# Attention of layer 0: filler products out, heads innermost, output bias on GpSimd, output copy on ScalarE, loads in another order

**Trace summary.** The page is one execution under the profiler, slowest core; times in us unless marked ns, Lnnn a source line. Parts: engine busy times, 40 slices in busy tenths (PEclk is TensorE's granted clock), DMA queues, the critical chain, the costliest instruction groups (busy, mean ns, idle before and its releaser), DMA issues.

```text
span 1152.4 us, 24863 instructions
## 1 busy us (share of the span) xinstructions
PE 1004.8 (87%) x8940; PEld 816.0 (71%) x8940; DVE 769.5 (67%) x1735; ACT 632.4 (55%) x1462; POOL 627.7 (54%) x690
## 2 busy tenths in 40 slices
PE   1499999899999899978778989999999998838994
PEld 0377777677679899856566767677777776638994
DVE  2788888834327766846998879555555567926674
ACT  1444545542236566557665777665566556534663
POOL 0055556530777427248876767545544447663753
PEclk9989999999989999989999999999999999867998
DMA  7970000000123234211000000000050000021334
GB/s 228 312 210 1 1 1 2 1 1 1 51 81 109 63 85 109 74 36 28 18 13 2 2 2 2 1 1 1 1 165 1 2 1 1 2 61 48 91 107 135
DMA packets 79738, 59.16 MB, mean 51 GB/s; under 512 B 13667, under 2 KB 72419, under 8 KB 79428
## 3 DMA queue, kind: packets, MB, share of 16 engines
q1 hardware_dynamic: 73028, 44.03, 13.5%
q0 software_dynamic: 6592, 13.58, 3.8%
HBM read 35.76 MB, written 25.07 MB: 53 GB/s over the span
## 4 chain that ended last, share of the span: by engine, by line
PE 58%; issue 13%; POOL 11%; DVE 11%; ACT 4%; SPq 2%; DVEq 1%; DMA 1%; POOLq 0%; ACTq 0%
PE psS L1174 9%; POOL ring L853 6%; PE psT L1670 5%; PE psO L1184 5%; PE psO L1734 5%; PE psS L1726 5%; PE psS L1184 3%; PE psO L1685 3%; PE psS L1659 3%; PE psO L1114 3%; PE psS L1103 3%; PE psO L1692 2%; DVE mx L1920 2%; PE psO L1625 1%; DVE x L1955 1%
## 5 line engine op out<-in xcount | busy, mean ns | idle before, releaser
L2033 POOL TENSOR_TENSOR ring<-ring,mx 128x1024 f32<-128x1024 f32 x96 | 182.0, 1904 | 121.8 <-DVE mx L1920 121.1
L1815 ACT ACTIVATE pT<-psT 128x512 f32<-128x512 f32 x192 | 114.5, 596 | 145.8 <-PE psT L1670 145.6
L1227 ACT ACTIVATE pT<-psS,b1copy 128x128 f32<-128x128 f32 x496 | 141.4, 368 | 92.4 <-PE psS L1174 92.4
L1174 PE MATMUL psS<-ring 128*128 128x128 f32 x992 | 137.9, 285 | 15.4 <-DVE ring L1278 12.0
L1174 PEld LDWEIGHTS psS<-ring 128*128 128x128 f32 x992 | 126.3, 200 | 17.7 <-DVE ring L1278 9.7
L1912 DVE TENSOR_TENSOR ring<-psS,bias 128x1024 f32<-128x1024 f32 x96 | 112.9, 1218 | 34.0 <-PE psS L1659 33.5
L1670 PE MATMUL psT<-ident,ring 128*128 128x128 f32 x768 | 124.0, 285 | 11.0 <-ACT pT L1815 7.9
L853 POOL TENSOR_TENSOR ring<-ring,rden 128x1024 f32<-128x1024 f32 x32 | 75.4, 2356 | 102.1 <-DVE rden L793 102.1
L1670 PEld LDWEIGHTS psT<-ident,ring 128*128 128x128 f32 x768 | 87.3, 144 | 51.9 <-issue 34.9
L1920 DVE TENSOR_REDUCE mx<-ring 128x16 f32<-128x1024 f32 x96 | 112.1, 1209 | 0.0
L1368 POOL DMA_INDIRECT xrows<-sorted_y,rows x64 | 61.9, 967 | 68.4 <-DMA sorted_y<-pT 35.7
(11 more groups left out here) (276 smaller groups left out, 2248.0 us busy)
## 6 DMA issues: line engine op xcount, KB each, us to landing
w<-w_dram SPq DMA_DIRECT2D x34, 256.0 KB, 6.1
sorted_x<-late SPq DMA_DIRECT2D x20, 256.0 KB, 3.8
ring<-sorted_x SPq DMA_DIRECT2D x20, 256.0 KB, 3.0
sorted_y<-pT SPq DMA_DIRECT2D x18, 256.0 KB, 2.4
sorted_z<-blank_dram SPq DMA_DIRECT2D x2, 1584.0 KB, 9.7
ring<-sorted_z SPq DMA_DIRECT2D x12, 256.0 KB
xrows<-token_y SPq DMA_DIRECT2D x8, 256.0 KB, 3.8
ctxz<-ctxz_dram SPq DMA_DIRECT2D x1, 1056.0 KB, 12.1
```

The source lines that it names most:

```text
L1174: mm = nc.tensor.matmul(psS[:, j % 2, f * P:(f + 1) * P], wcopy[:, j % 4, 0, f, :], xgT[:, s, t * P:(t + 1) * P], start=True, stop=True)
L1227: op = nc.scalar.activation(hs[:, j % 2, f, :], psS[:, j % 2, f * P:(f + 1) * P], func, bias=b1copy[:, j % 4, f:f + 1])
L1815: nc.scalar.activation(pT[:, u % 2, 4 * h:4 * h + 4, :].rearrange("p a q -> p (a q)"), psT[:, :], ACT.Exp).then_inc(s_pT, 1)
L2033: nc.gpsimd.tensor_tensor(rows_, rows_, mx[:, u % 4, 0:NH].rearrange("p h -> p h ()").broadcast_to([P, NH, SK]), ALU.subtract).then_inc(s_ ...
```

**Timings so far.**

| | us |
|---|---|
| median of three runs (1153.96 to 1156.45) | 1155.69 |
| the profiled execution | 1154.23 |
| its span | 1152.4 |

**Computes.**

```
x = x + jnp.tanh(g_xattn[0]) * _L0_xattn_ref(_layernorm(x, axis=-1), ctx_1024, ctx_1024, ...)

Q = query @ Wq_w.T + Wq_b
K = key @ Wk_w.T + Wk_b
V = value @ Wv_w.T + Wv_b
energy = jnp.einsum('bhqd,bhkd->bhqk', Qh, Kh) * scale
attn = jax.nn.softmax(energy, axis=1)
out = jnp.einsum('bhqk,bhkd->bhqd', attn, Vh)
return out @ Wo_w.T + Wo_b
```

**Modification.** Six edits, all for layer 0. (1) `keep_clock` and its calls go. (2) The output bias is no longer a product: `first_bias` on GpSimd adds the gated bias to x, chunk by chunk, once the chunk has been normalised. (3) The probabilities are laid out with eight heads innermost: the subtraction writes that order in two instructions, the sum over heads becomes one reduction, GpSimd's factor is repeated over eight neighbours, and the turn reads every eighth column; the host reorders the query and key weights to match. (4) `output` moves from VectorE to ScalarE, after the second copy of a round. (5) The loads are sorted: ident, x in two halves, the weights of layer 0, and ctxz after the small ones; each engine waits for what it needs. (6) The first norm is written out without loops and writes to `xrows`, so VectorE normalises all chunks without waiting for the turns; the first scores come after the second chunk.

```diff
-            sp_.dma_start(x[:], ins["x"].rearrange("(t p) d -> p t d", p=P)).then_inc(ld["x"], 16)
-            sp_.dma_start(ctxz[:], ins["ctxz"]).then_inc(ld["ctx"], 16)
-            sp_.dma_start(ident[:], ins["ident"]).then_inc(ld["const"], 16)
-            sp_.dma_start(hmask[:], ins["hmask"]).then_inc(ld["const"], 16)
-            sp_.dma_start(iota8[:], ins["iota8"].partition_broadcast(P)).then_inc(ld["const"], 16)
-            for l in range(LAYERS):
-                sp_.dma_start(wat[:, l], ins["wat"][l].rearrange("w i o -> i w o")).then_inc(ld["attw"], 16)
-            sp_.dma_start(bqk[:], ins["bqk"]).then_inc(ld["attw"], 16)
+            sp_.dma_start(ident[:], ins["ident"]).then_inc(ld["first"], 16)
+            for h in range(2):
+                sp_.dma_start(x[:, h * HT:(h + 1) * HT, :], ins["x"][h * HT * P:(h + 1) * HT * P].rearrange("(t p) d -> p t d", p=P)).then_inc(ld[f"x{h}"], 16)
+            sp_.dma_start(wat[:, 0], ins["wat"][0].rearrange("w i o -> i w o")).then_inc(ld["att0"], 16)
+            sp_.dma_start(hmask[:], ins["hmask"]).then_inc(ld["first"], 16)
+            sp_.dma_start(bqk[:], ins["bqk"]).then_inc(ld["att0"], 16)
             sp_.wait_ge(s_setup, 2)
             for h in range(2):
                 sp_.dma_start(bvh[64 * h:64 * h + 64, h * D // 2:(h + 1) * D // 2],
-                              ins["bv"][h].partition_broadcast(P // 2)).then_inc(ld["attw"], 16)
+                              ins["bv"][h].partition_broadcast(P // 2)).then_inc(ld["att0"], 16)
+            sp_.dma_start(bo0[:], ins["bo"][0].partition_broadcast(P)).then_inc(ld["att0"], 16)
+            sp_.dma_start(bo[:], ins["bo"].partition_broadcast(1)).then_inc(ld["att0"], 16)
+            sp_.dma_start(tg[:], ins["g"].partition_broadcast(P)).then_inc(ld["gate"], 16)
+            sp_.dma_start(ctxz[:], ins["ctxz"]).then_inc(ld["ctx"], 16)
+            for l in range(1, LAYERS):
+                sp_.dma_start(wat[:, l], ins["wat"][l].rearrange("w i o -> i w o")).then_inc(ld["attw"], 16)
             sp_.dma_start(bvc[:], ins["bvc"]).then_inc(ld["attw"], 16)
-            sp_.dma_start(bo[:], ins["bo"].partition_broadcast(1)).then_inc(ld["attw"], 16)
-            sp_.dma_start(tg[:], ins["g"].partition_broadcast(P)).then_inc(ld["gate"], 16)
+            sp_.dma_start(iota8[:], ins["iota8"].partition_broadcast(P)).then_inc(ld["const"], 16)
...
             if n == 0:
-                dve.wait_ge(ld["x"], 16)
-                with dve.Fori(0, NC) as c:
-                    statistics(0, c * CH, CH)
+                for h in range(2):
+                    dve.wait_ge(ld[f"x{h}"], 16)
+                    statistics(0, h * HT, HT)
...
+            for c in range(NC):
+                for t in range(c * CH, c * CH + CH - 1):
+                    op = nc.vector.tensor_scalar(xrows[:, t, :], x[:, t, :], mean[:, t:t + 1], y[:, t:t + 1], ALU.subtract, ALU.mult)
                 op.then_inc(q.xn.sem, 1)
...
+        def first_norm_scalar(act, evac_queries):
+            q = LN[0]
+            def normalise(c):
+                t = c * CH + CH - 1
+                nc.scalar.activation(xrows[:, t, :], x[:, t, :], ACT.Identity, bias=vr[:, 2, t:t + 1], scale=vr[:, 1, t:t + 1]).then_inc(q.xa.sem, 1)
+            def evac(c):
                 act.wait_ge(*q.xt(c + 1))
+                nc.scalar.activation(xnT[:, c * CT:(c + 1) * CT], psO[:, c % 2, :], ACT.Copy).then_inc(q.xnT.sem, 1)
+            act.wait_ge(s_rn, RN_STEPS)
+            normalise(0)
+            normalise(1)
+            evac(0)
+            normalise(2)
+            evac_queries(0, 0)
+            evac(1)
+            evac_queries(1, 1)
+            normalise(3)
+            for c in range(2, NC):
+                evac(c)
+                if c + 2 < NC:
+                    normalise(c + 2)
...
+            chunk(0)
+            pe.wait_ge(*q.xnT(1))
+            queries(0)
+            chunk(1)
+            pe.wait_ge(*AT[0].qT(1))
+            queries(1)
+            scores(0, 0, True)
+            for c in range(2, NC):
+                chunk(c)
...
-                if not isinstance(b, int) or b > 1:
-                    keep_clock(psS[:, 0, 0:P], 4)
...
-                    mm = nc.tensor.transpose(psT[:, i * P:(i + 1) * P], sp[:, j, p * P:(p + 1) * P], ident[:])
+                    mm = nc.tensor.transpose(psT[:, i * P:(i + 1) * P], sp[:, j, :].rearrange("p (n a) -> p a n", a=NP)[:, p, :], ident[:])
...
-                if known(k, 1, NT):
-                    pe.wait_ge(*q.pT(2 * u))
-                    keep_clock(psT[:, 0:P], 3)
...
-                    nc.tensor.matmul(psO[:, qt, 256:256 + D], attnT[:, qt, :], wat[:, l, 3, :], start=True, stop=False)
-                    nc.tensor.matmul(psO[:, qt, 256:256 + D], ones1[:, :], bo[:, l, :], start=False, stop=True).then_inc(q.y.sem, 1)
+                    nc.tensor.matmul(psO[:, qt, 256:256 + D], attnT[:, qt, :], wat[:, l, 3, :], start=True, stop=True).then_inc(q.y.sem, 1)
...
+            pe.wait_ge(ld["att0"], 6 * 16)
+            pe.wait_ge(ld["ctx"], 16)
...
+            pe.wait_ge(ld["const"], 7 * 16)
...
+            def output(u, qt):
+                act.wait_ge(*q.o(u + 1))
+                nc.scalar.activation(attnT[:, qt, :], psO[:, qt, 0:P], ACT.Copy).then_inc(q.attnT.sem, 1)
-                if known(k, 2):
-                    act.wait_ge(*q.o(u - 1))
...
+                if k:
+                    output(u - 1, 1 - qt)
...
+            act.wait_ge(ld["att0"], 6 * 16)
+            act.wait_ge(s_rn, 5)
+            nc.scalar.activation(vr[:, 2], vr[:, 0], ACT.Sqrt).then_inc(LN[0].std.sem, 1)
...
-                nc.vector.tensor_tensor(sp[:, j, :].rearrange("p (g h k) -> p g h k", g=NG, h=GH),
-                                        src.rearrange("p g (h k) -> p g h k", h=GH),
-                                        mx[:, j, :].rearrange("p (a c k) -> p a c k", a=1, c=1).broadcast_to([P, NG, GH, SK]),
-                                        ALU.subtract).then_inc(q.sub.sem, 1)
+                for e in range(2):
+                    op = nc.vector.tensor_tensor(sp[:, j, e * S * 2:(e + 1) * S * 2].rearrange("p (k g h) -> p k g h", g=NG // 2, h=GH),
+                                                 src[:, 2 * e:2 * e + 2].rearrange("p g (h k) -> p k g h", h=GH),
+                                                 mx[:, j, :].rearrange("p (k a c) -> p k a c", a=1, c=1).broadcast_to([P, SK, NG // 2, GH]),
+                                                 ALU.subtract)
+                op.then_inc(q.sub.sem, 1)
...
-                src, at, n = sp[:, j, :], 0, NH * SK // 2
-                for k in range(4):
-                    to = rd if n == SK else hsum[:, at:at + n]
-                    nc.vector.tensor_tensor(to, src[:, 0:n], src[:, n:2 * n], ALU.add).then_inc(q.esum.sem, 1)
-                    dve.wait_ge(*q.esum(4 * u + k + 1))
-                    src, at, n = to, at + n, n // 2
+                rows = sp[:, j, :].rearrange("p (e k a) -> p k e a", e=2, a=NP)
+                nc.vector.tensor_reduce(rd, rows, AXXY, ALU.add).then_inc(q.esum.sem, 1)
...
-            def output(u, qt):
-                dve.wait_ge(*q.o(u + 1))
-                nc.vector.tensor_copy(attnT[:, qt, :], psO[:, qt, 0:P]).then_inc(q.attnT.sem, 1)
...
+        def first_bias(pool):
+            pool.wait_ge(s_tg, 1)
+            nc.gpsimd.tensor_tensor(bo0[:], bo0[:], tg[:, 0:1].broadcast_to([P, D]), ALU.mult).then_inc(s_b0, 1)
+            pool.wait_ge(s_b0, 1)
+            for c in range(NC):
+                pool.wait_ge(*LN[0].xn(c + 1))
+                pool.wait_ge(*LN[0].xa(c + 1))
+                xc = x[:, c * CH:(c + 1) * CH, :]
+                nc.gpsimd.tensor_tensor(xc, xc, bo0[:].rearrange("p (t d) -> p t d", t=1).broadcast_to([P, CH, D]), ALU.add).then_inc(s_b0, 1)
...
-                buf = sp[:, j, :].rearrange("p (h k) -> p h k", k=SK)
-                rd = rden[:, j % 2, :].rearrange("p (a k) -> p a k", a=1)
+                buf = sp[:, j, :].rearrange("p (e k a) -> p e k a", e=2, a=NP)
+                rd = rden[:, j % 2, :].rearrange("p (e k a) -> p e k a", e=1, a=1)
                 pool.wait_ge(*q.erec(u + 1))
-                nc.gpsimd.tensor_tensor(buf, buf, rd.broadcast_to([P, NH, SK]), ALU.mult).then_inc(q.prob.sem, 1)
+                nc.gpsimd.tensor_tensor(buf, buf, rd.broadcast_to([P, 2, SK, NP]), ALU.mult).then_inc(q.prob.sem, 1)

...
+            first_bias(pool)
...
-            dve.wait_ge(s_tg, 1)
-            dve.wait_ge(ld["const"], 9 * 16)
             ln_vector(dve, 0)
             att_vector(dve, 0)
...
-        "wat": np.stack([np.stack([by_half(T(a[w.format(n)])) if n == "v" else T(a[w.format(n)]) for n in "qkvo"]) for w, _ in att]),
-        "bqk": np.ascontiguousarray(np.stack([np.stack([a[b.format(n)] for n in "qk"]) for _, b in att]).transpose(2, 0, 1)),
```

(51 more changed lines are left out.)

68 lines of the change are left out of this document (12 added, 56 removed).

**Outcome.** New time over old: 0.9625, so faster.

The changed kernel takes 1114.4 us (median of 10 runs, 1111.3 to 1116.5) where the kernel before, run beside it, takes 1156.1 (10 runs): a ratio of 0.9625, 95% interval 0.9602 to 0.9648. The profiled execution took 1116.5 us with a span of 1114.6, so the two profiled executions are 37.7 us apart. 36.7 of that lies ahead of the shared expert (250.96 before, 214.31 after); the rest of the kernel takes 901.4 us before and 900.3 after.

What follows compares the result with a forecast made beforehand. TensorE, carrying fillers, was taken to bound layer 0's attention, with VectorE next. Head -13.5, first rounds 0, 24 rounds -24.5 and drain -4 sum to -42.0: 1154.2 to 1112.2, predicted as 1114 us against the median; range 1099 to 1138.

Steps and rivals of the forecast that it cites:

- Steady state: Rounds 4 to 28 of layer 0's attention: 5.97 us a round falls to 4.95, -24.5 us (bounds -31 and -14).
- ScalarE's queue becomes the link: Rival: the copy holds up ScalarE's exponential by 0.28 us each round, 5.23 a round, 1121 us; chance 0.07.
- Drain: End of the attention stage, 224.94 to 250.96 us: fillers and bias products leave, -4 us (bounds -2 and -6).
- First four rounds: From 57.41 to 81.72 us: fillers leave but the clock may rise later, 0 us (bounds -4 and +6).
- Head: Stretch before the first round: earlier loads and a shorter stretch to the first turn, -13.5 us (bounds -9 and -17).
- VectorE's round: VectorE's own work per attention round: 5.30 us falls to 4.66 as copy and addition tree leave and one reduction comes.
- The copy on ScalarE: ScalarE takes the copy of head outputs, about 0.28 us a round, with no wait charged (bounds 0 and 0.28).
- GpSimd's scaling: Scaling in each attention round, factor repeated over 8 heads: kept at 2.36 us, the bound only if above 3.7.
- The bias additions: Eight GpSimd additions in the head, about 1.2 us each, 9.4 in all, costed at nothing as GpSimd was otherwise free.
- Strided loads: Rival: the turn's weight loads with a step of 8 elements bound TensorE, 5.31 us a round, 1127 us; chance 0.18.
- The clock stays low: Rival: without fillers TensorE's clock does not rise, 7.3 us a round, about 1183 us, slower; chance 0.06.
- The signs that the prediction set itself: Right: first product near 18 us, first round near 44, rounds of 4.9 to 5.0; wrong: clock 0.50 past 80 us.

Runs made afterwards that it cites:

- the kernel with halves: Changed kernel with ScalarE's four normalisations split into two halves of two in later rounds, GpSimd's deviations left in place: 1098.2 us, ratio 0.9506.
- the first try: Changed kernel with ScalarE's normalisations in two halves, GpSimd's deviations one round earlier and the turn one round later: 1120.7 us, ratio 0.9669.

**Why the prediction came out as it did.**

*The step that failed is "Steady state".* It carried over the 5.5% by which the old round exceeded its bound engine, got 4.95 us, and had no term for a wait that the old loop covered. With the gap closed a round takes 4.83 us, 4.7% above VectorE's 4.61, so the percentage was not far off for a loop without it: 24 rounds give -27.4 us, 2.9 beyond the forecast. With the gap open it is 5.33, 15.6% above: -15.2 us, 9.3 short of it. The old TensorE was late enough to cover most of ScalarE's normalisations; take 1.35 us of fillers out of its round and it arrives at the copy before ScalarE is ready. The wait of 0.75 us in the kernel before was the sign that could have been read. *ScalarE's queue becomes the link* named the right engine among the rivals, but for the copy's 0.28 us, not for the normalisations.

*Drain*: -0.25 instead of -4 by the same gap, 3.38 us at 193.16, and a low clock until about 202. With the gap closed it is -5.8 (20.18 us). The bias products that leave there are six, not five.

*First four rounds*: -4.5 instead of 0. With the fillers back they take 22.9 us (41.16 to 64.06) instead of 19.8, so about 3 of it are the fillers: TensorE was the bound there too, busy 22.17 of the 23 us from 41 to 64 in that run.

*Head*: -16.65 instead of -13.5. ctxz landed at 17.6 (18 forecast) and the first turn followed at 22.28 (23.2); the stretch to the first round, left at 20.79, took 18.48. The run with the old loads shows that all but 0.3 of the head's gain needs the new loads and waits.

*VectorE's round*: 4.61 (4.66), reduction, split subtraction and all. *The copy on ScalarE*: of its gain of 0.28 a round, 0.07 is seen in the run on the kernel with halves, and none that can be told in the other. *GpSimd's scaling* was kept at 2.36 us and takes 1.967: with the factor repeated over eight neighbours it is nearest to the row of 1.904. What that saved, no run shows. *The bias additions* cost nothing that can be told, but not for the reason given: they take 1.30 us each instead of 1.2 and hold VectorE up for 5 us, which the wait for ScalarE hides.

*Strided loads* as the bound: refuted. The page "SBUF — State Buffer" of the Trainium skill, section "Door 1: The DMA port swizzle", charges each access that crosses into a new line. By the rows it is true that the turn's loads pay, 195 against 141 ns, and the time is not 1127.

*The clock stays low*: wrong as put, for it rises by itself at about 52 us and holds without fillers in the run with halves. But it falls behind each of the gaps, and stretches of 0.83 to 0.91 mean that a fifth to a third of the time between 80 and 180 us ran at 1.2 GHz. The argument from the later layers does not reach this case, and the record does not say why: TensorE has gaps as long there, in a stretch of the kernel before where the clock is granted in full:

```profile
570.05 0.65 PE L1685 MATMUL psO<-pT,late 128*32 128x128 f32 x16 [2.35 <-DVE vraw L1929]
```

So a rule by the length of the wait alone, as the expectation for the kernel before without its fillers has it, does not hold for the whole kernel. It is shown that closing the gap ends the low clock here, but not which gaps bring it. How the 12 us of the rounds divide between gap and clock is not settled either; closing the gap removes both.

*The signs that the prediction set itself* tell the same. TensorE's first product came near 18 us, and the first round earlier than 44 (40.76). Rounds of 4.9 to 5.0 us, VectorE idle below 8% (15% from 64 to 188 us) and weight loads at 0.14 us did not come; a granted clock of 0.50 past 80 us, set down as a sign of being wrong, did.

*Four terms missed in both directions and the sum hit: that is luck.* +9.3 and +3.7 against -4.5 and -3.2 leave 5.3 us in the profiled executions; the medians, with a profile of after 2 us above its median and one of before 2 us under its, stand 41.6 apart.

**What to carry to other kernels.**

Before filler work or any other slack is removed, look for what its time covers: list every wait of the bound engine by releaser, and for each releaser what else stands in its queue, side chains for later stages too. Price the new round by what arrives late when the engine arrives early, not by the old loop's percentage of coupling alone. And when a stall is to be closed, check each instruction that is moved against the queue that it moves into: the first try here moved the same gap to another engine.
